# Rotary queries and keys: one projection with a DMA exchange of partner rows, in place of two projections

**Profiler page.** The page is one execution under the profiler, slowest core; times in us unless marked ns, Lnnn a source line. Parts: engine busy times, 40 slices in busy tenths (PEclk is TensorE's granted clock), DMA queues, the critical chain, the costliest instruction groups (busy, mean ns, idle before and its releaser), DMA issues. The chain is left out here.

```text
span 2494.3 us, 44727 instructions
## 1 busy us (share of the span) xinstructions
PE 2130.8 (85%) x12912; PEld 1254.6 (50%) x12913; DVE 1548.9 (62%) x3346; ACT 1281.7 (51%) x3047; POOL 758.0 (30%) x688
## 2 busy tenths in 40 slices
PE   4699989989999979997126999999999999996991
PEld 3366666666676656664123444434443444332671
DVE  5587768767777742222547777767777777761331
ACT  1255555545555545564000666656666666665440
POOL 0343433334343401111736033223231313110115
PEclk9999999999999989998556999989999999998995
DMA  8000000000000011111200000000000000001112
GB/s 260 26 16 16 28 20 16 16 17 27 21 16 16 18 51 39 39 39 44 72 13 9 1 1 1 7 5 1 1 9 2 1 1 9 1 1 66 43 46 73
DMA packets 53802, 67.99 MB, mean 27 GB/s; under 512 B 9313, under 2 KB 42977, under 8 KB 52962
## 3 DMA queue, kind: packets, MB, share of 16 engines
q1 hardware_dynamic: 43618, 45.03, 5.6%
q0 software_dynamic: 9984, 20.47, 2.7%
HBM read 41.35 MB, written 24.12 MB: 26 GB/s over the span
## 5 line engine op out<-in xcount | busy, mean ns | idle before, releaser
L1343 ACT ACTIVATE a_probT<-ps 128x512 f32<-128x512 f32 x1024 | 558.0, 599 | 344.5 <-PE ps L1188 344.2
L1251 DVE TENSOR_REDUCE a_halfmax<-ps 128x2 f32<-128x1024 f32 x512 | 616.2, 1222 | 175.9 <-PE ps L1137 158.9
L1188 PE MATMUL ps<-a_qm,a_padded 128*128 128x512 f32 x1024 | 378.8, 451 | 5.1 <-ACT a_probT L1343 5.1
L1078 POOL TENSOR_SCALAR a_padded<-a_ks,strip 128x1024 fp32r<-128x1024 f32 x64 | 180.9, 2842 | 594.0 <-PE ps L1188 588.9
L1188 PEld LDWEIGHTS ps<-a_qm,a_padded 128*128 128x128 f32 x1024 | 176.1, 189 | 235.1 <-ACT a_probT L1343 155.1
L1137 PE MATMUL ps<-a_ks,a_qs 32*128 32x512 f32 x1024 | 268.1, 519 | 26.2 <-DVE a_halfmax L1251 11.7
L357 PE MATMUL ps<-a_xnb,a_w_qk 128*128 128x512 f32 x512 | 254.0, 621 | 35.2 <-DMA a_w_qk<-in_qkv 19.5
L1199 PE MATMUL ps<-a_probT,a_vaug 128*32 128x512 f32 x2048 | 276.4, 612 | 0.7 <-ACT a_probT L1343 0.7
L316 POOL TENSOR_TENSOR a_qk<-a_rope 128x512 f32<-128x512 f32 x128 | 163.2, 1287 | 357.7 <-DVE a_rope L450 356.7
L535 ACT ACTIVATE a_prob<-a_masked,a_negmax 128x256 f32<-128x256 f32 (+1 forms) x512 | 247.0, 486 | 14.6 <-DVE a_negmax L467 14.6
L805 POOL DMA_DIRECT2D rows_out<-e_y x120 | 64.7, 540 | 474.6 <-DVE e_y L890 435.9
(11 more groups left out here) (187 smaller groups left out, 3395.5 us busy)
## 6 DMA issues: line engine op xcount, KB each, us to landing
a_w_qk<-in_qkv SPq DMA_DIRECT2D x16, 512.0 KB, 3.5
e_xt<-rows_in SPq DMA_DIRECT2D x120, 64.0 KB, 1.7
rows_out<-e_y POOLq DMA_DIRECT2D x120, 64.0 KB, 1.8
rows_in<-n_zeros SPq DMA_DIRECT2D x1, 4864.0 KB, 29.3
up<-in_up SPq DMA_DIRECT2D x2, 2048.0 KB, 14.6
down<-in_down SPq DMA_DIRECT2D x2, 2048.0 KB, 7.6
rows_in<-n_zeros SPq DMA_DIRECT2D x1, 2816.0 KB, 38.5
x<-in_x SPq DMA_DIRECT2D x8, 256.0 KB, 4.4
```

Source lines behind the costliest of these rows:

```text
L1078: nc.gpsimd.tensor_scalar(padded[:, k % 2, i, :], ks[:, k % 2, :].bitcast(F32), strip[:, 2 + i:3 + i], None, ALU.mult).then_inc(padded_rea ...
L1188: nc.tensor.matmul(ps[:, 4 + (k * NSCORE + u) % 3, :], padded[:, k % 2, i, kt * P:(kt + 1) * P], qm[:, k % 2, qc * CH:(qc + 1) * CH], star ...
L1251: nc.vector.tensor_reduce(halfmax[:, k % 2, t, 2 * pair:2 * pair + 2, c], banks, AX.X, ALU.max, negate=True).then_inc(dve_free, 1)
L1343: nc.scalar.activation(probT[:, u % NPB, :], ps[:, 4 + (k * NSCORE + u) % 3, :], ACT.Exp, scale=HD1 ** -0.5).then_inc(exped, 1)
```

**Starting point.**

| | us |
|---|---|
| median of 3 runs (lowest, highest) | 2509.73 (2497.12, 2515.42) |
| the profiled execution, its time | 2496.01 |
| its span | 2494.3 |
| PE busy in the span | 2130.8 (85%) |
| DVE busy | 1548.9 (62%) |
| ACT busy | 1281.7 (51%) |
| POOL busy | 758.0 (30%) |

**Computes.**

```python
def _apply_rope(x):                       # x: (b, heads, s, 64)
    ...
    x1, x2 = jnp.split(x, 2, axis=-1)
    rot = jnp.concatenate([-x2, x1], axis=-1)
    return x * cos + rot * sin
...
q = _apply_rope(proj(Wq, bq))             # proj: hidden @ W.T + b
k = _apply_rope(proj(Wk, bk))
v = proj(Wv, bv)
...                                       # kcat, vcat: previous block, own block
scores = jnp.einsum('bhnqd,bhnkd->bhnqk', qb, kcat) * scale
scores = jnp.where(valid[None, None], scores, -1e+30)
attn = jax.nn.softmax(scores, axis=-1)
ctx = jnp.einsum('bhnqk,bhnkd->bhnqd', attn, vcat)
return merged @ Wo.T + bo                 # merged: ctx with the heads side by side
```

**Patch.** Each unit now holds both pairs of heads of one kind (16 units a sequence, two 512-column matmuls each, all of them with plain weights). ScalarE copies the projection, with its bias, from PSUM to `lifted_qk`. SyncE then issues four DMAs a unit that write `lifted_qk` into `qk` with partner blocks of 32 partitions exchanged. VectorE multiplies `lifted_qk` by the cosine, one step later than before; GpSimd multiplies the exchanged copy by the sine and adds the two. The splits take a whole unit in one pass of 1024 columns, and units start one step earlier ahead of their blocks.

```diff
...
 MASKED = -1e30
 BANK = 512
 CH = 512
-QKV = 8 * P + GH * HD
-NB0 = 10
+QKV = 4 * P + GH * HD
+NB0 = 6
 HI, LO = 24, 25
 
 
...
 
     sem, start = count_from_one(nc, sem)
     xnb = sb("a0_xnb", [P, S])
-    w_qk, w_v = sb("a0_w_qk", [P, 8 * P]), sb("a0_w_v", [P, GH * HD])
+    w_qk, w_v = sb("a0_w_qk", [P, 4 * P]), sb("a0_w_v", [P, GH * HD])
     rope = sb("a0_rope", [P, 2, 2, CH])
-    NQK = 4
-    qk = sb("a0_qk", [P, NQK, CH])
+    qk, lifted_qk = sb("a0_qk", [P, 2, 2, CH]), sb("a0_lifted_qk", [P, 2, 2, CH])
 
 
     q_hi, q_lo = sb("a0_q_hi", [P, 2, S], F32R), sb("a0_q_lo", [P, 2, S], F32R)
...
 
     qk_loaded, v_loaded, xnb_ready = sem("a0_qk_loaded"), sem("a0_v_loaded"), sem("a0_xnb_ready")
     projected, rotated, qk_ready = sem("a0_projected"), sem("a0_rotated"), sem("a0_qk_ready")
+    lifted, turned = sem("a0_lifted"), sem("a0_turned")
+    swapped = [sem(f"a0_swapped{j}") for j in range(2)]
     hi_ready, q_lo_ready, k_lo_ready = sem("a0_hi_ready"), sem("a0_q_lo_ready"), sem("a0_k_lo_ready")
     v_projected, v_ready = sem("a0_v_projected"), sem("a0_v_ready")
     scored, masked_ready, prob_ready = sem("a0_scored"), sem("a0_masked_ready"), sem("a0_prob_ready")
...
     out_ready, out_added, recip_done = sem("a0_out_ready"), sem("a0_out_added"), sem("a0_recip_done")
 
     NB = G * TB
-    NU = G * 8
-    HEAD, LOOP, TAIL = range(-4, TB), range(TB, NB + TB), range(TB, NB + 4)
+    NU = G * 4
+    HEAD, LOOP, TAIL = range(-5, TB), range(TB, NB + TB), range(TB, NB + 4)
 
     def unit(u):
 
-        return u // 8, u // 4 % 2, u // 2 % 2, u % 2
-
-    def split_before(u):
-
-        return u // 4 * 2 + u % 2
+        return u // 4, u // 2 % 2, u % 2
 
     def is_block(m, last):
         return 0 <= m and not (last and m >= NB)
 
     def units_at(s, last):
 
-        first, r = {4: 0, 5: 2, 0: 4, 1: 6}, s % 8
-        g = (s + 4) // 8 if r >= 4 else s // 8
+        kind, g, n = {3: ("qk", (s + 5) // 8, 0), 4: ("qk", (s + 5) // 8, 1), 7: ("qk", (s + 5) // 8, 2), 0: ("qk", s // 8, 3),
+                      1: ("v", s // 8, 0), 2: ("v", s // 8, 1)}.get(s % 8, ("", -1, 0))
         if g < 0 or last and g >= G:
             return []
-        if r in first:
-            return [("qk", g * 8 + first[r] + i) for i in range(2)]
-        return [("v", g * 2 + (r == 2))] if r in (7, 2) else []
-
-
-    uses = [[use for s in range(-4, stop) for use in ([("score", s)] if is_block(s, last) else []) + units_at(s, last)]
+        return [(kind, g * (4 if kind == "qk" else 2) + n)]
+
+
+    uses = [[use for s in range(-5, stop) for use in ([("score", s)] if is_block(s, last) else []) + units_at(s, last)]
             for last, stop in ((False, LOOP.stop), (True, TAIL.stop))]
     assert sum(1 for s in LOOP for _ in [s] + units_at(s, False)) % 2 == 0
 
...
             with sp.Fori(0, B) as b:
                 for g in range(G):
                     weights = qkv_dram[:, g, :]
-                    sp.wait_ge(projected, ONE + b * NU + g * 8)
-                    sp.dma_start(w_qk[:], weights[:, 0:8 * P]).then_inc(qk_loaded, 16)
+                    sp.wait_ge(projected, ONE + b * NU + g * 4)
+                    sp.dma_start(w_qk[:], weights[:, 0:4 * P]).then_inc(qk_loaded, 16)
                     sp.wait_ge(v_projected, ONE + b * 2 * G + 2 * g)
-                    sp.dma_start(w_v[:], weights[:, 8 * P:]).then_inc(v_loaded, 16)
+                    sp.dma_start(w_v[:], weights[:, 4 * P:]).then_inc(v_loaded, 16)
+                    for u in range(4 * g, 4 * g + 4):
+                        sp.wait_ge(lifted, ONE + b * NU + u + 1)
+                        for half in range(4):
+                            to, of = half * 32, (half ^ 1) * 32
+                            sp.dma_start(qk[to:to + 32, u % 2, :, :], lifted_qk[of:of + 32, u % 2, :, :]).then_inc(swapped[u % 2], 16)
 
         @block.gpsimd
         def _(pool):
             with pool.Fori(0, B) as b:
                 def add_rotation(u):
+                    _, c, _ = unit(u)
+                    pool.wait_ge(swapped[u % 2], ONE + (b * (NU // 2) + u // 2 + 1) * 64)
+                    nc.gpsimd.tensor_tensor(qk[:, u % 2, :, :], qk[:, u % 2, :, :],
+                                            sin[:, None, tokens(c)].to_broadcast([P, 2, CH]), ALU.mult).then_inc(turned, 1)
+                    pool.wait_ge(turned, ONE + b * NU + u + 1)
                     pool.wait_ge(rotated, ONE + b * NU + u + 1)
-
-                    if u < NQK:
-                        pool.wait_ge(k_lo_ready, ONE + b * NU // 2)
-                    else:
-                        pool.wait_ge(k_lo_ready if unit(u - NQK)[2] else q_lo_ready, ONE + b * NU // 2 + split_before(u - NQK) + 1)
-                    nc.gpsimd.tensor_tensor(qk[:, u % NQK, :], rope[:, u % 2, 0, :], rope[:, u % 2, 1, :], ALU.add).then_inc(qk_ready, 1)
+                    nc.gpsimd.tensor_tensor(qk[:, u % 2, :, :], qk[:, u % 2, :, :], rope[:, u % 2, :, :], ALU.add).then_inc(qk_ready, 1)
 
                 def split_queries(u):
-                    _, c, _, pair = unit(u)
+                    _, c, _ = unit(u)
                     pool.wait_ge(hi_ready, ONE + b * NU + u + 1)
-                    nc.gpsimd.tensor_tensor(q_lo[:, pair, tokens(c)], qk[:, u % NQK, :], q_hi[:, pair, tokens(c)].bitcast(F32),
+                    nc.gpsimd.tensor_tensor(q_lo[:, :, tokens(c)], qk[:, u % 2, :, :], q_hi[:, :, tokens(c)].bitcast(F32),
                                             ALU.subtract).then_inc(q_lo_ready, 1)
 
                 pool.wait_ge(v_projected, ONE + b * 2 * G)
                 alone(pool)
                 nc.gpsimd.tensor_copy(xnb[:], xnT[:, bass.ds(b * S, S)]).then_inc(xnb_ready, 1)
-                for u in range(0, NU, 4):
-                    for stage, at in ((add_rotation, u), (add_rotation, u + 1), (split_queries, u), (split_queries, u + 1),
-                                      (add_rotation, u + 2), (add_rotation, u + 3)):
-                        stage(at)
-                    if u % 8:
-                        scatter.step(pool, b * G + u // 8)
+                for u in range(0, NU, 2):
+                    add_rotation(u)
+                    add_rotation(u + 1)
+                    split_queries(u)
+                    if u % 4:
+                        scatter.step(pool, b * G + u // 4)
 
         @block.tensor
         def _(pe):
...
                     if what == "score":
                         pe.wait_ge(masked_ready, ONE + (b * NB + n + 1) * GH)
                     elif what == "qk":
-                        pe.wait_ge(rotated, ONE + b * NU + n + 1)
+                        pe.wait_ge(lifted, ONE + b * NU + n + 1)
                     elif what == "v":
                         pe.wait_ge(v_ready, ONE + b * 2 * G + n + 1)
                     return pair_of(use, last)
 
                 def project(u):
-                    g, c, kind, pair = unit(u)
-                    if u % 8 == 0:
+                    g, c, kind = unit(u)
+                    if u % 4 == 0:
                         pe.wait_ge(qk_loaded, ONE + b * G * 16 + (g + 1) * 16)
                         pe.wait_ge(xnb_ready, ONE + b + g // G + 1)
                     banks = begin(("qk", u))
-                    for half in range(2):
-                        at = ((kind * 2 + pair) * 2 + half) * P
-                        ins = nc.tensor.matmul(banks[:, half, :], w_qk[:, at:at + P], xnb[:, tokens(c)], start=True, stop=True)
+                    for pair in range(2):
+                        at = (kind * 2 + pair) * P
+                        ins = nc.tensor.matmul(banks[:, pair, :], w_qk[:, at:at + P], xnb[:, tokens(c)], start=True, stop=True)
                     ins.then_inc(projected, 1)
 
                 def project_values(u):
...
                 def score(m):
                     g, n = m // TB, m % TB
                     if n in (0, TB // 2):
-                        half = 2 if n == 0 else 4
-                        pe.wait_ge(q_lo_ready, ONE + b * NU // 2 + g * 4 + half)
-                        pe.wait_ge(k_lo_ready, ONE + b * NU // 2 + g * 4 + half)
+                        half = 1 if n == 0 else 2
+                        pe.wait_ge(q_lo_ready, ONE + b * NU // 2 + g * 2 + half)
+                        pe.wait_ge(k_lo_ready, ONE + b * NU // 2 + g * 2 + half)
                     begin(("score", m))
                     k0, kn = (n - 1) * W if n else 0, 2 * W if n else W
                     for pair in range(2):
...
         def _(dve):
             def program(b, stages, last):
                 def rotate(u):
-                    g, c, kind, pair = unit(u)
-                    dve.wait_ge(projected, ONE + b * NU + u + 1)
+                    _, c, _ = unit(u)
+                    dve.wait_ge(lifted, ONE + b * NU + u + 1)
                     dve.wait_ge(qk_ready, ONE + b * NU + max(u - 1, 0))
-                    banks = pair_of(("qk", u), last)
-                    for half, table in ((0, cos), (1, sin)):
```

(58 more changed lines are left out.)

**Forecast.** The prediction took TensorE to bound the attention stage before and after the change. It summed 2510 - 122 (projections dropped) + 20 (ScalarE's waits) + 5 (start) = 2413 us, range 2385 to 2460.

**Effect.** The kernel now needs 2.0% more time.

The kernel became slower. The median is 2554.88 us (2553.72 to 2557.0, 4 runs) against 2503.6 us for the kernel before beside it: a ratio of 1.020, interval 1.0154 to 1.0246. The forecast was 2413 us.

A forecast was written before the change was run, and what follows sets the result against it.

The forecast's parts named there:

- What was removed: Projections of queries and keys on TensorE: four units fewer a group, 4 x 1.9 = 7.6 us, 122 us in all.
- So TensorE stays the bound.: Attention stage: TensorE, busy 93.74 of 100 us, still bounds it; added work on ScalarE and GpSimd lies beside it.
- my 77 us: ScalarE's two added 128x512 copies from PSUM a unit: 128 x 0.6 = 77 us, its share rising to about 75%.
- The latency of the exchange: Lift to rotated key: 10 us, some 5 us of it exchange; ScalarE's wait costs 0 to 2 us a group, 20 us.
- GpSimd's passes: GpSimd in the attention stage: from 12 to 20 passes of 1.29 us a group, 26 us of some 43.
- The start: Start of the attention stage: some 5 us more, added to the forecast sum.
- The strongest way to the other side: Exchanges over 10 us each stall ScalarE in four blocks a group, 9 us a group more: 2555 us; slower by over 1%: 0.05.
- the 2510 us that I started from: Whole kernel before the change: the time from which the forecast sum starts, 2510 us.

**Why the prediction was wrong.**

- **What was removed was sized right.** A unit is one step of the projection of queries or keys, over 512 tokens; eight a group of four heads became four. I took 4 x 1.9 = 7.6 us a group, 122 us of TensorE's work. At full clock a unit takes 1.88 to 1.98 us before and 1.98 us after, and half the instructions are gone. TensorE's busy time in the first attention fell by 77 us only, as the mean granted clock fell there from 0.98 to 0.93; by an estimate from these two, that is up to 45 us of the difference. My sum had nothing for the clock.

- **The step that failed: "So TensorE stays the bound."** I compared busy shares and concluded that the new work on ScalarE would lie beside TensorE's. ScalarE's added time was near my 77 us (451 to 519 us busy, 59% of a stage of 878 us), and yet TensorE went from 64 to 198 us idle. The bound became a loop between two engines that are both partly idle. **This is the main cause.** What frees the projection's PSUM banks moved from VectorE's products to a copy on ScalarE (the lift), behind the exponentials; they stand behind another copy, which waits for a transpose that TensorE issues only after its projection, and the next projection waits for the banks. That loop is 6.6 us long, where TensorE has 5.4 us of work. With the lift alone moved ahead of the exponentials the kernel took 2506.3 us and not 2554.9: 48.6 us, the largest share that any single edit gave, and the first attention was 62.7 us shorter. A chain through the transposes was there before the change too, since VectorE's products stood behind a copy that waits for them; but a block then had two units of work for TensorE, and it waited 1.1 us in all for those products. What changed is that the chain got longer than TensorE's work in the block. ScalarE's copies of the projected values stood in a like loop already before the change (13.6 us of waits then, 30.3 us after); moving them as well, in a kernel that had the lift and the next sequence's token copy moved up already, took the time from 2480.8 to 2449.1 us.

- **A wait that I did not look for.** Units start one block earlier, in the block right after the last value projection of a sequence. Before, a block without a projection stood between, and GpSimd used it to end its scatter (the write of normalised tokens for the experts) and copy the next sequence's tokens: the wait was 1.5 us in all. After, TensorE stands 9.7 us three times, and then runs for a while at half clock: these blocks last 17.8, 17.9 and 16.8 us, their like 6.6 us. With GpSimd's token copy moved ahead of its last subtraction for the queries and its last scatter they last 6.6 us too, and the first attention is 33.7 us shorter; the median was 2532.3 us, 22.6 us less, with a second attention that was 10 us longer in the profiled execution. With this and the lift ahead of the exponentials the kernel took 2480.8 us, 74.1 us less than the changed kernel, so the two add.

- **The latency of the exchange was sized right, its place was not.** I counted 10 us from the lift to the rotated unit, and 20 us of loss in a wait of ScalarE once a group. The trace has 4.2 us from the end of a lift to GpSimd's sine product, then 2.4 + 2.4 us. With the four DMAs a unit left out the kernel took 2542.1 us, 12.8 us less (15.9 us in the first attention). Of TensorE's waits it was those for the next sequence's tokens (29.0 to 21.3 us) and the one ahead of the first scores (14.7 to 11.7 us) that shrank.

- **GpSimd's passes were counted as time beside the bound.** They are not quite. VectorE's 128x256 copy to `a_wide` (one over the sums of the probabilities, which TensorE takes in ahead of the context product) takes 0.29 us alone and up to 2.49 us beside such a pass, and TensorE waits for it. With lift, token copy and value copies all moved up, cutting the sine product and the sum to 32 of each 512 columns took 2449.1 us to 2420.5 us. TensorE then still waited 48.8 us for `a_wide`; up to 32 us of that are copies held by GpSimd, nearly all by its last full pass, the subtraction that makes the low part of the queries.

- **The start** was 5 us by my count; the first scores begin at 101.2 us and not at 93.6 us, 7.6 us later.

- **The strongest way to the other side** named 2555 us, which is the measured time, but by exchanges of over 10 us; they take 4.2 us. The number agrees by luck, and the cause is another.

The edits together bring back what was missing, but they do not close the sum. From 2554.9 us, 74 us by the lift and the token copy moved up, 32 us by the value copies and 29 us by GpSimd's passes give 2420 us, near the forecast 2413 us. That it ends so near is partly luck: the loop of the value copies was in the kernel before too, so a part of its 32 us was already in the 2510 us that I started from; the last edit leaves out work that I had counted as done; and 48.8 us of waits for `a_wide` remain, where there were 17.3 us before the change. How much of the last step is latency and how much VectorE's longer instructions stays open, but for 6 us of latency at the start.

**What to carry to other kernels.**

When a change moves the instruction that frees a PSUM bank to another engine, write down what that engine has ahead of it in order, and what those instructions wait for; if the list comes back to TensorE's own later work, the period is the length of that loop, whatever the busy shares say. Put the release at the place where the engine was idle anyway (here ScalarE waited 2.0 us a block on average for the transposes), and check the seams between outer loop turns whenever work starts a stage earlier. An idle stretch of TensorE has to be priced with the half clock that follows it: waits of 9.7 us made blocks up to 11 us longer. And where an edit touches one stage, measure that stage; here an untouched one varied by 22 us between executions.

**What the runs showed of the hardware.**

- **A VectorE instruction with its inputs in SBUF and a GpSimd pass excluded each other.** In the changed kernel, GpSimd's sine product and VectorE's copy beside it (timeline, GpSimd, then VectorE):

```profile
631.46 2.34 POOL L312 TENSOR_TENSOR a_qk<-a_qk,sin 128x1024 f32<-128x1024 f32 x1 [1.52 <-DMA a_qk<-a_lifted_qk]
```

```profile
632.01 1.93 DVE L482 COPY a_wide<-a_rinv 128x256 f32<-128x256 f32 x1
633.87 0.41 DVE L463 CUSTOM_DVE_ANT_0 a_masked<-ps,mask 128x256 f32<-128x256 f32 x1
...
640.10 0.29 DVE L482 COPY a_wide<-a_rinv 128x256 f32<-128x256 f32 x1
```

  The copy that takes 0.29 us ended at 633.94, 0.14 us after the pass did, at 633.80. In the whole kernel 47 copies that met one of the two rotation passes took over 0.4 us, and they ended 0.15 us behind the pass at the median. The cosine product, with both inputs in SBUF, ran 1.22 us at the median and up to 2.83 us, and GpSimd's own sine product 2.34 to 3.44 us; the masking, with one input in PSUM, kept its 414 ns (425 at most before, 426 after). This agrees with the Trainium skill, "SBUF — State Buffer", section "Who interferes with whom": the port pair that the two engines share is an exclusive lock; an instruction of VectorE with two inputs in SBUF meets it, a copy can run in a two-port mode and then meets it as well, and an instruction with at most one SBUF input, outside those modes, stays clear of it. That the copy to `a_wide`, with one input in SBUF, runs in such a mode is not shown by any run here.

- **The clock fell in short idle stretches and cost again afterwards.** Around a wait for `a_wide` of 3.62 us, which ended at 531.9 us, TensorE's windows read (PE busy, granted clock):

```profile
520.00:528.00 8.00, 7.25 (x67) 1.00 0.08 16
528.00:532.00 4.00, 0.38 (x4) 0.82 0.00 0
532.00:541.00 9.00, 9.00 (x42) 0.51 0.27 62
```

  For 9 us it was busy throughout at a mean of 0.51, and a unit took 3.78 us where it takes 1.98. That these are the two levels of one gate, 2.4 and 1.2 GHz, is what the Trainium skill says in "TensorE: Matmul & The Clock Gate", section "What's actually happening"; the trace agrees, 3.78 being nearly twice 1.98.

- **An exchange between partitions inside SBUF** of 128 KB landed 2.3 us after its issue; four issued one after the other, 0.59 us each at the median, were in place 4.2 us after the lift. GpSimd's sine product, which without the exchange began 0.1 us after the lift, began then.
